# Attention pooling of 8 by 8 pixel groups: probabilities as weights in four column tiles, pixels as the passing operand, neighbouring pairs interleaved

## What was changed

The sum's operands are swapped: the turned probabilities of two groups (32 columns, so one of four column tiles) are the weights, and the 128 columns of turned pixels pass. The sums therefore come out with heads on the partitions and channels in the columns; ScalarE copies them to a buffer in SBUF (`kept`), eight transposes of TensorE turn them back, and VectorE copies them in four parts into `ctx`. The sums now land in `psA`, the turned sums in the banks `psT` that the pixel turns use. The order of each engine is rewritten: the turns and copies of pair n - 1 come after the scores of pair n, the pixel turns and queries of pair n + 1 are spread between the steps of pair n, and the mean is taken two pairs ahead. The loop covers four bodies; the others are written out.

```diff
--- before.py
+++ after.py
...
+    HALF = G // 2
...
+        kept = room_v[:, PAIRS * G:PAIRS * G + 2 * 512].rearrange("p (c w d) -> p c w d", c=2, w=4)
...
-        def pipeline(engine, front, mid, back):
-
-            front(0, 0)
-            with engine.Fori(0, PAIRS // 2 - 1) as i:
-                for u in range(2):
-                    mid(i * 2 + u, u)
-                    front(i * 2 + (u + 1), 1 - u)
-                    back(i * 2 + u, u)
-            n = PAIRS - 2
-            mid(n, 0)
-            front(n + 1, 1)
-            back(n, 0)
-            mid(n + 1, 1)
-            back(n + 1, 1)
+        def pipeline(engine, start, body, end):
+
+            start()
+            body(0, 0, None)
+            with engine.Fori(0, PAIRS // 2 - 2) as i:
+                body(i * 2 + 1, 1, i * 2)
+                body(i * 2 + 2, 0, i * 2 + 1)
+            for n in range(PAIRS - 3, PAIRS):
+                body(n, n % 2, n - 1)
+            end()
+
+        last_pair = lambda n: isinstance(n, int) and n == PAIRS - 1
 
...
+                def query(n, first=False):
                     pe.wait_ge(s["meaned"], n + 1)
+                    if not first:
+                        pe.wait_ge(s["qb_saved"], n)
                     M(psC[:, 0, 0:G], wq, q_at(n), start=True, stop=True).then_inc(s["q_made"], 1)
-                    for w in range(8):
-                        pe.wait_ge(s["regrouped"], n * 8 + (w + 1))
-
-                        if isinstance(n, int):
-                            if n * 8 + w >= 2:
-                                pe.wait_ge(s["x_saved"], n * 8 + w - 1)
-                        else:
-                            pe.wait_ge(s["x_saved"], n * 8 + w - 1)
-                        for r in range(R):
-                            g = w * 8 + 2 * r
-                            mm = nc.tensor.transpose(psT[w % 2][:, r * 128:(r + 1) * 128], xr[:, u, g:g + 2, :], ident[:, :])
-                        mm.then_inc(s["x_turned"], 1)
...
+                def turn_x(n, u, w, before):
+
+                    pe.wait_ge(s["regrouped"], n * 8 + (w + 1))
+                    if w >= 2:
+                        pe.wait_ge(s["x_saved"], n * 8 + (w - 1))
+                    elif before is not None:
+                        pe.wait_ge(s["ctx_saved"], before * 2 + (w + 1))
+                    elif n:
+                        pe.wait_ge(s["x_saved"], n * 8 + (w - 1))
+                    for r in range(R):
+                        g = w * 8 + 2 * r
+                        mm = nc.tensor.transpose(psT[w % 2][:, r * 128:(r + 1) * 128], xr[:, u, g:g + 2, :], ident[:, :])
+                    mm.then_inc(s["x_turned"], 1)
+
+                def query_bias(n, u):
                     pe.wait_ge(s["q_saved"], n + 1)
...
-                def back(n, u):
+                def turn_p(n, following):
                     pe.wait_ge(s["probs"], n + 1)
-
-                    pe.wait_ge(s["qk_saved"], later(n))
+                    pe.wait_ge(s["qk_saved"], following + 1)
                     for w in range(8):
                         mm = nc.tensor.transpose(psA[:, w // 4, (w % 4) * 128:(w % 4 + 1) * 128], z[:, 2 * w:2 * w + 2, :], ident[:, :])
                     mm.then_inc(s["p_turned"], 1)
+
+                def sum_x(n, u):
                     pe.wait_ge(s["p_saved"], n + 1)
-                    pe.wait_ge(s["qb_saved"], later(n))
                     for w in range(8):
                         for r in range(R):
-                            at = (w % 4 * R + r) * 2 * IH
-                            mm = M(psC[:, w // 4, at:at + 2 * IH], xT[:, u, w, r, :], pT[:, w, r, :, :], start=True, stop=True)
-                    mm.then_inc(s["ctx"], 1)
-                    pe.wait_ge(s["ctx_saved"], n + 1)
-
-                later = lambda n: n + 2 if not isinstance(n, int) else min(n + 2, PAIRS)
-                q_at = lambda n: q[:, n, :] if isinstance(n, int) else q[:, bass.ds(n, 1), :].rearrange("p a g -> p (a g)")
+                            mm = M(psA[r * 32:(r + 1) * 32, w // 4, (w % 4) * 128:(w % 4 + 1) * 128], pT[:, w, r, :, :], xT[:, u, w, r, :],
+                                   start=True, stop=True, tile_position=(0, r * 32))
+                        if w % 4 == 3:
+                            mm.then_inc(s["ctx"], 1)
+
+                def turn_ctx(n, x_after):
+                    for c in range(2):
+                        pe.wait_ge(s["ctx_kept"], n * 2 + (c + 1))
+                        if x_after:
+                            pe.wait_ge(s["x_saved"], n * 8 + (15 + c))
+                        else:
+                            pe.wait_ge(s["ctx_saved"], n * 2 - 1 + c)
+                        for w in range(4):
+                            mm = nc.tensor.transpose(psT[c][:, w * 128:(w + 1) * 128], kept[:, c, w, :], ident[:, :])
+                        mm.then_inc(s["ctx_turned"], 1)
+
+                def start():
+                    query(0, first=True)
+                    for w in range(8):
+                        turn_x(0, 0, w, None)
+                    query_bias(0, 0)
+                    query_keys(0)
+
+                def body(n, u, before):
+                    score(n, u)
+                    if before is not None:
+                        turn_ctx(before, True)
+                    if last_pair(n):
+                        turn_p(n, n)
+                        sum_x(n, u)
+                        return
+                    query(n + 1)
+                    for w in range(4):
+                        turn_x(n + 1, 1 - u, w, before)
+                    query_bias(n + 1, 1 - u)
+                    turn_x(n + 1, 1 - u, 4, before)
+                    query_keys(n + 1)
+                    for w in (5, 6):
+                        turn_x(n + 1, 1 - u, w, before)
+                    turn_p(n, n + 1)
+                    turn_x(n + 1, 1 - u, 7, before)
+                    sum_x(n, u)
...
+                def ctx_keep(n):
+                    for c in range(2):
+                        act.wait_ge(s["ctx"], n * 2 + (c + 1))
+                        nc.scalar.copy(kept[:, c, :, :], psA[:, c, :].rearrange("p (w d) -> p w d", w=4)).then_inc(s["ctx_kept"], 1)
...
+                def body(n, u, before):
+                    if last_pair(n):
+                        exp(n)
+                        p_save(n)
+                        ctx_keep(n)
+                        return
+                    for w in (0, 1):
+                        x_save(n + 1, 1 - u, w)
+                    exp(n)
+                    for w in (2, 3, 4):
+                        x_save(n + 1, 1 - u, w)
+                    a_save(n + 1, 1 - u)
+                    for w in (5, 6):
+                        x_save(n + 1, 1 - u, w)
+                    p_save(n)
+                    x_save(n + 1, 1 - u, 7)
+                    ctx_keep(n)
...
+                def save_ctx(n):
+                    for c in range(2):
+                        dve.wait_ge(s["ctx_turned"], n * 2 + (c + 1))
+                        for i in range(2):
+                            last = V.tensor_copy(ctx_of(n, i, c), psT[c][i * 64:(i + 1) * 64, :].rearrange("d (g i h) -> d i h g", i=2, h=H)[:, i, :, :])
+                        last.then_inc(s["ctx_saved"], 1)
...
+                def start():
+                    mean(0, 0)
+                    queries(0, 0)
+                    mean(1, 1)
+
+                def body(n, u, before):
+                    add_bias(n, u)
+                    if before is not None:
+                        save_ctx(before)
+                    shift(n)
+                    if not last_pair(n):
+                        queries(n + 1, 1 - u)
+                    norm(n)
+                    if not (isinstance(n, int) and n + 2 >= PAIRS):
+                        mean(n + 2, u)
...
```

More of the change, by code:

```diff
@@ L1819, in pool_tokens @@
     IH = 2 * H
+    HALF = G // 2
     with stage(nc, tag, "ones", "masks", "summed", "sums", "regrouped", "meaned", "q_made", "q_saved", "spread", "qk_made", "qk_saved",
                "qb_made", "qb_saved", "scores", "scored", "maxed", "shifted", "exped", "totals", "inverted", "probs",
-               "x_turned", "x_saved", "p_turned", "p_saved", "ctx", "ctx_saved", "v_made", "v_saved", "o_made", "out", "passed") as (s, sb, ps):
+               "x_turned", "x_saved", "p_turned", "p_saved", "ctx", "ctx_kept", "ctx_turned", "ctx_saved", "v_made", "v_saved", "o_made", "out", "passed") as (s, sb, ps):
         xr = sb("xr", [128, 2, G, L])
@@ L1897, in _ @@
                 M = nc.tensor.matmul
-                def front(n, u):
+                q_at = lambda n: q[:, n, :] if isinstance(n, int) else q[:, bass.ds(n, 1), :].rearrange("p a g -> p (a g)")
+                def query(n, first=False):
                     pe.wait_ge(s["meaned"], n + 1)
+                    if not first:
+                        pe.wait_ge(s["qb_saved"], n)
                     M(psC[:, 0, 0:G], wq, q_at(n), start=True, stop=True).then_inc(s["q_made"], 1)
```

(101 more changed lines are left out.)

## The computation

```python
# b = 16 images, d = 64 channels, 64 groups an image (n), L = 64 pixels a group, NH = 8 heads
q = x.reshape(b, d, gw, GS, gh, GS).mean(axis=(3, 5))
q = q.reshape(b, d, n).transpose(0, 2, 1).reshape(b * n, 1, d)
kv = kv.transpose(0, 1, 3, 2, 4, 5).reshape(b * n, L, d)
qp = (q @ Wq.T + bq).reshape(b * n, 1, NH, dh).transpose(0, 2, 1, 3)
kp = (kv @ Wk.T + bk).reshape(b * n, L, NH, dh).transpose(0, 2, 1, 3)
vp = (kv @ Wv.T + bv).reshape(b * n, L, NH, dh).transpose(0, 2, 1, 3)
scores = jnp.einsum('bhqd,bhkd->bhqk', qp, kp) / jnp.sqrt(jnp.float32(dh))
attn = jax.nn.softmax(scores, axis=-1)
ctx = jnp.einsum('bhqk,bhkd->bhqd', attn, vp)
ctx = ctx.transpose(0, 2, 1, 3).reshape(b * n, 1, d)
out = q + ctx @ Wo.T + bo
```

## The kernel as it stood

| | us |
|---|---|
| median of 3 runs (2746.04 to 2751.43) | 2746.67 |
| the profiled execution's own time | 2751.31 |
| its span in the trace | 2749.3 |
| PE busy, whole span | 1785.8 (65%) |
| PE busy from 120 to 180 us | 50.02 of 60.00 |
| DVE, ACT, POOL busy from 120 to 180 us | 24.80, 15.02, 12.98 |
| granted TensorE clock from 120 to 180 us, as a share of full speed | 0.67 |

### Its profile

One profiled execution on the slowest core, in us unless ns is written; L12 is line 12 of the kernel. 1 busy time (PEld: TensorE's weight loads), 2 busy tenths in 40 slices (PEclk: granted clock), 3 DMA queues, 4 the chain that ended last, 5 costly groups with the idle time before them and its releaser, 6 DMA issues. The chain is left out here.

```text
span 2749.3 us, 35899 instructions
## 1 busy us (share of the span) xinstructions
PE 1785.8 (65%) x13318; PEld 1399.3 (51%) x13318; DVE 1420.0 (52%) x3621; ACT 668.8 (24%) x1395; POOL 1150.7 (42%) x1157
## 2 busy tenths in 40 slices
PE   2788664287477457785365755765497685674588
PEld 1677443156355445665364755654397432353444
DVE  3444236724823741447826956322674786466544
ACT  2222023223223121332122000212200285243312
POOL 3110000677777777777777888773100000000000
PEclk9766665565565556555555555556599588755579
DMA  5200000121122112212121111220000001000000
GB/s 182 88 31 0 8 1 1 42 53 53 49 53 53 51 51 53 53 50 52 48 82 45 42 43 41 52 52 23 1 1 2 0 1 38 1 1 1 1 1 4
DMA packets 42302, 96.50 MB, mean 35 GB/s; under 512 B 20206, under 2 KB 22958, under 8 KB 40729
## 3 DMA queue, kind: packets, MB, share of 16 engines
q0 software_dynamic: 33280, 68.22, 9.5%
q1 hardware_dynamic: 5432, 23.82, 2.4%
q10 hardware_dynamic: 3425, 2.27, 0.3%
HBM read 93.97 MB, written 0.27 MB: 34 GB/s over the span
## 5 line engine op out<-in xcount | busy, mean ns | idle before, releaser
L326 POOL DMA_INDIRECT beside_got<-in_f_table,beside_idxT x1040 | 1074.5, 1033 | 476.2 <-issue 314.5
L339 PE MATMUL beside_sums<-beside_spread,beside_got 128*128 128x8 f32 x2080 | 424.5, 339 | 276.2 <-DMA beside_got<-in_f_table,beside_idxT 257.1
L339 PEld LDWEIGHTS beside_sums<-beside_spread,beside_got 128*128 128x128 f32 x2080 | 415.6, 302 | 295.0 <-issue 288.0
L351 ACT COPY beside_f_kv<-beside_sums 128x40 f32<-128x40 f32 (+2 forms) x143 | 30.1, 211 | 669.9 <-PE beside_sums L339 669.9
L1467 PE MATMUL f_edges_c<-f_edges_hot 128*104 128x260 bf16 x960 | 111.5, 280 | 30.9 <-DVE f_edges_hot L1517 30.7
L1467 PEld LDWEIGHTS f_edges_c<-f_edges_hot 128*104 128x104 bf16 x960 | 110.0, 130 | 32.5 <-DVE f_edges_hot L1517 31.5
L1944 PE MATMUL tok_c<-tok_pt,tok_xt 128*128 128x32 f32 x512 | 104.3, 386 | 10.1 <-ACT tok_pt L1983 10.1
L1944 PEld LDWEIGHTS tok_c<-tok_pt,tok_xt 128*128 128x128 f32 x512 | 103.2, 315 | 12.1 <-ACT tok_pt L1983 12.1
L1185 DVE TENSOR_TENSOR f_hist_hot_hi<-f_hist_digits,beside_digit 128x1518 bf16<-128x1518 bf16 x45 | 78.0, 1734 | 58.5 <-PE f_hist_h L1144 58.5
L1885 POOL COPY tok_xr<-images 128x512 f32<-128x512 f32 x56 | 42.5, 808 | 140.8 <-PE tok_s L1928 140.5
L1673 PE MATMUL f_gat_banks<-f_gat_z,f_gat_hp 104*32 104x260 f32 x320 | 78.1, 399 | 19.2 <-DVE f_gat_z L1763 19.2
(11 more groups left out here) (504 smaller groups left out, 3672.4 us busy)
## 6 DMA issues: line engine op xcount, KB each, us to landing
beside_got<-in_f_table,beside_idxT POOLq DMA_INDIRECT x1040
images<-in_x SPq DMA_DIRECT2D x8, 2048.0 KB
w_f_w<-in_f_w SPq DMA_DIRECT2D x1, 1536.0 KB
beside_src<-in_f_src SPq DMA_DIRECT2D x1, 1024.0 KB
beside_dst<-in_f_dst SPq DMA_DIRECT2D x1, 1024.0 KB
w_tok_wv<-in_tok_wv SPq DMA_DIRECT2D x1, 512.0 KB
w_a_wkv<-in_a_wkv ACTq DMA_DIRECT2D x1, 512.0 KB
w_f_keys<-in_f_keys ACTq DMA_DIRECT2D x1, 512.0 KB, 3.3
```

What stands on the lines that cost most here:

```text
L326: pool.indirect_dma_start(out=self.got[:, n % RING * BT + k, :], out_offset=None, in_=self.table, in_offset=bass.IndirectOffsetOnAxis(ap=s ...
L339: mm = self.nc.tensor.matmul(self.sums[:, (j * BT + k) * 8:(j * BT + k + 1) * 8], self.got[:, n % RING * BT + k, :], self.spread[:, (n * B ...
L351: self.nc.scalar.copy(self.kv[:, :, n * BT:(n + count) * BT], self.sums[:, 0:count * BT * 8].rearrange("p (n h) -> p h n", h=8)).then_inc( ...
```

## Measured

Change in run time: -4.2%.

| | before | after |
|---|---|---|
| median | 2746.9 us (4 runs) | 2632.47 us (2626.37 to 2637.76, 4 runs) |
| ratio, with its 95% interval | | 0.9579 (0.9554 to 0.9605) |
| span of the profiled execution | 2749.3 us | 2624.6 us |
| mean step, from a pair's sum to the next pair's (seven steps) | 31.6 us | 17.4 us |
| end of the pooling stage (start of the GpSimd memset behind it) | 329.65 us | 218.10 us |

The kernel is 114.4 us faster by the medians. In the two traces the pooling stage, in which the change was made, ends 111.6 us earlier. The two profiled executions differ by 124.7 us; the other 13 us lie behind the stage, in code that is the same in both kernels, and are not shown to be an effect of the change.

A forecast was written before the change was run, and what follows sets the result against it. TensorE was taken to set the order, with the step falling 11 us to 20.5 us. Seven steps save 78 us, the last pair about 11 less 2, together 87 us, giving 2660 us, range 2634 to 2690 us.

The forecast's parts named there:

- TensorE sets the order in this stage, and the sum is its largest block: Pooling stage: TensorE runs almost without pause through 31.6 us per pair; the sum's 64 records take 12.11 us.
- The swapped sum takes 3.7 us, as the scores did: New pooling sum: 4,096 columns in four tiles, priced at the scores' 3.67 us; about 8.5 us leave each pair's chain.
- All other terms of the step, from the bias to the eviction: New step besides scores and sum: bias and maximum 2.5, copies 1.6, shift 1.3, queries 1.9, normalisation 2.9, turns 1.1, eviction 1.2 us.
- A higher clock is only the low end: Pooling step: a higher granted clock would give a step of 17 us, the range's low end of 2634 us.
- The last pair saves 11 us less 2 for its exposed copy and turn: Last pair of the pooling stage: about 11 us saved, less 2 us for a copy and turn nothing hides.
- The copies and turns fall under the next pair's steps: Eight turns (1.06 us) and two ScalarE copies (0.59 us each) hidden; VectorE copies, about 1.6 us, between maximum and shift.
- Crossed waits on shared banks could leave no overlap: Pooling stage, slower case: TensorE's 17, VectorE's 15, ScalarE's 9 us in a row, 41 us a pair, 2,822 us; chance 0.03.

## Review

### Why the direction was right and the size was not

The main cause of the measured gain is the swap of the sum's operands: the sum went from 12.11 us, most of it at half the clock, to 1.96 us at the full clock, and the scores behind it, at the full clock too, from 3.67 to 2.04 us. With the swap alone, in the old order, the kernel is 82.9 us faster; with the new order and the old sum it is 25.1 us faster; with both it is 114.4 us faster. The kernel took 2632.47 us where 2660 was forecast, below 2634, the low end of the range.

- *TensorE sets the order in this stage, and the sum is its largest block.* This held: TensorE was busy 193 of the 248 us of the old stage. The sum is on the path in the new order too: with each sum computed four times the block grew by 5.24 us and the kernel by 42.8 us, about eight times 5.24.
- *The swapped sum takes 3.7 us, as the scores did.* This step failed. The comparison with the scores was sound, since both pass 4,096 columns in four tiles, but the scores' 3.67 us were read at half the clock. The sum measured 1.96 us and the scores 2.04 us. Together that is 3.3 us less in a step and 23 us over seven, and what the forecast missed in the steps is 22 us (seven of 17.4 us instead of 20.5). Only the last pair's sum, which ran at half the clock, took 3.64 us, as forecast. All other terms of the step, from the bias to the eviction, came to 13.5 us where 13.1 stood.
- *A higher clock is only the low end.* This failed with it: the low end, a step of 17 us, is nearly what came. The old sum does not hold the clock. In the kernel before it was at half at the latest 2.4 us into each sum and still at half through most of the scores; a part of these falls began ahead of the sum or at its start. With the old sum in the new order the clock fell 2.7 to 4.5 us into seven of the eight sums, and the scores behind them took 3.2 to 3.7 us. With the new sum in the old order seven of the eight scores took 2.07 us. With each new sum computed four times, seven blocks of 7.2 us were at full clock throughout, and in the eighth, which began at half, the clock rose; the last old sum, which began at half, stayed there for 13.86 us. So the swap took away the block and, with it, the price that the steps behind it paid. Which feature of the old sum does this, the 128-column weights, the 32 columns that pass or the missing column tiles, was not tried.
- *The last pair saves 11 us less 2 for its exposed copy and turn.* From the last sum's start to the product with the value weights 15.35 us became 6.27, so 9.1, as forecast, though partly by luck: the sum saved 10.2 us (13.86 to 3.64) and the copy and turn cost 1.1, so both terms were about 1 us too large. Not foreseen was that product itself: 10.21 us became 7.13 at full clock. Seven steps (99.6 us), the last pair (9.1) and this product (3.1) make up the 111.6 us by which the stage ends earlier in the traces; the 2.8 us from there to the 114.4 of the medians are not traced to a cause.
- *The copies and turns fall under the next pair's steps.* The turns did, and the place of both is worth some 18 us: with the turns and copies put back behind their own sum, ahead of the mean, the kernel took 2650.8 us. The copies are still on the path where they stand now, 1.74 us between maximum and shift in each step, as forecast (1.6).
- *Crossed waits on shared banks could leave no overlap.* They did not: the step is 17.4 us, where 41 us stood for no overlap, and TensorE is busy 96 of 135 us.

The Trainium skill, on the page "TensorEngine Tiling (Array Packing)", section "When to Use Tiling", advises a swap of the two operands with four column tiles where the passing side has 32 columns; the trace agrees, with 3.64 us for 13.86 where both ran at half the clock. Its page "TensorE: Matmul & The Clock Gate", section "What's actually happening", says that activity of the engine releases a clock that is low by default; the old sum, which the rows show busy 1.00 of each microsecond, would by that reading have stayed at full clock, and the trace has it at 0.50, so the measurement decides.

### What to carry to other kernels

A duration that stands in for a new operation has to be read with the granted clock of its own stretch; one at half the clock behind a block that the change removes is no price for the new order. Products with wide weights and few passing columns can be worth turning round when the narrow side fits a column tile, even if the result has to be turned back: here the turning back cost 1.09 us of TensorE and two ScalarE copies of 0.59 us, which lie beside other work, and 1.74 us of VectorE copies, which do not. An engine's queue order is the next thing to look at: a copy that waits for another engine should not stand ahead of work that is ready (some 18 us here).

### What was not expected of the hardware

- TensorE's clock halved inside a block in which the rows show it busy without a pause: 1.00 until about 138 us, 0.50 to about 158 us, with the sum, the scores and pixel turns in between. An old sum that began at half the clock stayed there for all its 13.86 us, while in a block of the swapped products that began at half the clock rose to full.
- The same sum of 32 products took 9.8 to 13.9 us as 128-column weights with 32 passing columns, most of it at half the clock, and in four column tiles 1.95 us at full clock and 3.64 at half; four of these sums in a row took 7.20 us at a clock of 1.00.
